# Twelve more warm-up matmuls, and x's transposes between two blocks of weights

## What was changed

Twenty-one warm-up matmuls are issued in place of nine. The four transposes of x come after those of the first block of weights (qu), ahead of those of the second (ku), and no longer after both. On ScalarE and VectorE the moves of ku's halves out of PSUM go behind xn_hi and xn_lo to match.

```diff
-        WARM_UP = 9
+        WARM_UP, KEEP_WARM = 9, 12
@@ tensor
-            for _ in range(WARM_UP):
+            for _ in range(WARM_UP + KEEP_WARM):
                 mm(b_att[:, 0:P], p_last[0][:, 0, :], p_last[0][:, 0, :], start=True, stop=True)
             pe.wait_ge(s["consts_made"], N_CONSTS)
-            for k in range(4):
+            for k in range(2):
                 turn_weights(k)
             pe.wait_ge(s["xn_ready"], 1)
             for t in range(NT):
                 last = nc.tensor.transpose(b_q[:, tile(t)], xn[:, t, :], ident[:, :])
             last.then_inc(s["xt_made"], 1)
+            for k in range(2, 4):
+                turn_weights(k)
             multiply_weights(0)
@@ scalar
             move_weights(0)
-            move_weights(2)
             act.wait_ge(s["xt_made"], 1)
             a(xn_hi[:, :], b_q[:, :], ACT.Copy).then_inc(s["xhi_made"], 1)
+            move_weights(2)
@@ vector
             move_weights(1)
-            move_weights(3)
             dve.wait_ge(s["xhi_made"], 1)
             low_part(xn_lo[:, :], b_q[:, :], xn_hi[:, :]).then_inc(s["xlo_made"], 1)
+            move_weights(3)
```

## The computation

```python
def layer(x):                                   # x: 8 batches, 512 x 128
    x = x + layernorm(attention(layernorm(x), w_qkv, w_out))
    return x + layernorm(ffn(layernorm(x), router, shared, 15 experts))

def attention(x, w_qkv, w_out):
    qu, ku, vu, q, k, v = heads(x @ w_qkv)      # six blocks of 8 heads x 128
    la = where(causal, 0, sigmoid(scale * qu @ ku.T))
    su = la_blocks @ vu_blocks                  # 128 keys each
    scores = where(causal, scale * q @ k.T, -inf) - silu(su)
    return merge(softmax(scores) @ v) @ w_out
```

## The kernel as it stood

| | |
|---|---|
| time, median of 3 runs | 133.93 us (133.31 to 134.25) |
| the profiled execution's own time | 133.96 us |
| its span, slowest core (core 1) | 132.2 us |
| spans of cores 0 to 7 | 131.7, 132.2, 131.9, 131.7, 130.5, 131.8, 130.3, 131.2 us |
| TensorE busy | 121.2 us, 92% |
| VectorE, ScalarE, GpSimd busy | 70%, 67%, 39% |
| DMA requests for q, k and v | handed out between 2.76 and 5.0 us |
| first transpose of weights, cores 0, 2, 4, 5, 6 | 9.18, 9.52, 7.51, 8.69, 7.94 us |

### Its profile

The page is one execution under the profiler, slowest core; times in us unless marked ns, Lnnn a source line. Parts: engine busy times, 40 slices in busy tenths (PEclk is TensorE's granted clock), DMA queues, the critical chain, the costliest instruction groups (busy, mean ns, idle before and its releaser), DMA issues.

```text
span 132.2 us, 2599 instructions; the slowest of 8 cores (130.3 to 132.2 us)
## 1 busy us (share of the span) xinstructions
PE 121.2 (92%) x897; PEld 115.0 (87%) x897; DVE 93.2 (70%) x308; ACT 88.5 (67%) x233; POOL 51.6 (39%) x85
## 2 busy tenths in 40 slices
PE   6629999999999999999999999999999999999920
PEld 6529979988898999999999989998999999999920
DVE  0423697608687889767788789899772698965591
ACT  3003846588867899879795895865968857577600
POOL 6300300340124556547555475516501273258320
PEclk9999999999999999999999999999999999999996
DMA  4799995800000000000000000000000000001001
GB/s 94 134 280 328 298 300 153 246 5 0 0 7 2 0 0 0 5 0 0 0 0 7 0 0 2 0 5 0 2 0 0 5 0 0 0 0 40 7 0 40
DMA packets 7501, 6.49 MB, mean 49 GB/s; under 512 B 544, under 2 KB 6720, under 8 KB 7488
## 3 DMA queue, kind: packets, MB, share of 16 engines
q1 hardware_dynamic: 7488, 6.32, 17.5%
HBM read 6.06 MB, written 0.26 MB: 48 GB/s over the span
## 4 chain that ended last, share of the span: by engine, by line
PE 81%; DMA 6%; DVE 4%; issue 3%; ACT 2%; POOLq 1%; POOL 1%; SPq 0%; DVEq 0%; ACTq 0%
PE bank L497 15%; PE bank L499 15%; PE bank L498 15%; PE bank L746 9%; PE bank L589 6%; DMA work<-in_w_qkv 6%; PE bank L558 5%; PE bank L775 3%; PE bank L792 3%; PE bank L605 2%; DVE wu_lo L1131 2%; PE bank L546 1%; PE bank L568 1%; DVE work L1186 1%; PE bank L714 1%
## 5 line engine op out<-in xcount | busy, mean ns | idle before, releaser
L411 POOL TENSOR_SCALAR work<-work,row_inv 128x512 f32<-128x512 f32 (+3 forms) x32 | 16.9, 533 | 16.8 <-DVE row_inv L1194 16.8
L915 ACT ACTIVATE work<-work,neg_max 128x512 f32<-128x512 f32 (+3 forms) x32 | 17.7, 556 | 8.3 <-DVE neg_max L1186 8.3
L746 PE MATMUL bank<-w,vu 128*128 128x128 f32 x120 | 16.9, 278 | 0.0
L989 ACT ACTIVATE vu<-bank,b 128x256 f32<-128x256 f32 x32 | 14.2, 475 | 4.0 <-PE bank L499 3.9
L1186 DVE CUSTOM_DVE_ANT_0 work<-bank,work 128x512 f32<-128x512 f32 (+3 forms) x32 | 14.9, 482 | 1.8 <-POOL work L402 1.5
L746 PEld LDWEIGHTS bank<-w,vu 128*128 128x128 f32 x120 | 15.2, 191 | 0.2
L1352 DVE SCALAR_TENSOR_TENSOR late<-bank,qu_t,late 128x128 f32<-128x128 f32 x38 | 10.9, 343 | 3.7 <-PE bank L746 3.6
L396 POOL TENSOR_TENSOR rstd<-var_eps,half_power 128x2 f32<-128x2 f32 (+1 forms) x7 | 5.3, 753 | 20.1 <-DVE var_eps L1105 20.0
L1131 DVE TENSOR_TENSOR p_lo<-bank,p_hi 128x384 fp32r<-128x384 f32 (+2 forms) x26 | 12.2, 491 | 1.1 <-ACT p_hi L927 1.0
L589 PE MATMUL bank<-ident,work 128*128 128x128 f32 x80 | 11.7, 275 | 0.0
L402 POOL TENSOR_SCALAR_AFFINE_SELECT work<-work 128x512 f32<-128x512 f32 x8 | 5.1, 637 | 16.4 <-DVE work L1177 16.4
(11 more groups left out here) (165 smaller groups left out, 378.1 us busy)
## 6 DMA issues: line engine op xcount, KB each, us to landing
vu<-in_w_qkv SPq DMA_DIRECT2D x4, 512.0 KB, 11.1
work<-in_w_qkv SPq DMA_DIRECT2D x2, 512.0 KB, 8.7
late<-in_eW SPq DMA_DIRECT2D x1, 960.0 KB
w<-in_eW SPq DMA_DIRECT2D x1, 960.0 KB
late<-in_w_out SPq DMA_DIRECT2D x1, 512.0 KB, 14.7
x_in<-in_x SPq DMA_DIRECT2D x1, 256.0 KB, 3.2
out<-late SPq DMA_DIRECT2D x2, 128.0 KB, 1.8
late<-in_sW SPq DMA_DIRECT2D x1, 64.0 KB
```

The lines of the kernel that those rows point to most:

```text
L411: g.tensor_scalar(probs(u, c), probs(u, c), row_inv[:, c:c + 1], 1.0, ALU.mult, ALU.mult).then_inc(s["row_normed"], 1)
L746: last = mm(YE_BANK[k % len(YE_BANK)][:, tile(t)], hidden[:, e, tile(t)], w2[:, e, :], start=True, stop=True)
L915: a(probs(u, c), probs(u, c), ACT.Exp, bias=neg_max[:, c:c + 1], scale=-1.0, accum_out=row_sum[:, c:c + 1]).then_inc(s["row_exped"], 1)
L989: a(hidden[:, e, 0:w], HID_BANK[k % len(HID_BANK)][:, 0:w], ACT.Relu, bias=b1[:, e:e + 1]).then_inc(s["hid_ready"], 1)
```

## Measured

Change in run time: -0.77%.

| | before | after |
|---|---|---|
| time, median of 13 executions | 134.09 us (133.31 to 134.25) | 133.04 us (132.61 to 133.59) |
| ratio, after to before | | 0.9923, 95% interval 0.9909 to 0.9936 |
| the profiled execution's own time | 133.96 us | 132.70 us |
| its span, slowest core | 132.2 us (core 1) | 130.9 us (core 3) |
| spans of cores 0 to 7 | 131.7, 132.2, 131.9, 131.7, 130.5, 131.8, 130.3, 131.2 | 129.7, 130.7, 130.0, 130.9, 130.2, 130.9, 130.4, 130.7 |

The change makes the kernel 0.77% faster: less than the forecast of 132.6 us (1.0%), and within its range.

The account below looks back on a forecast made before the run. TensorE was taken to set the pace (busy 92% of the span). The first value product coming 1.45 us earlier on core 1, about 1.0 on cores 0 and 2, gives span 132.2 to 130.9 and time 132.6 us, range 131.8 to 133.6.

Parts of the forecast that it names:

- The clock rises during the longer warm-up and survives the gap behind it: TensorE's start: clock up near 5.5 us, warm-up over near 8.1 to 8.5, one microsecond idle should not lose it.
- The end is then set by the landing of k, the fifth block of weights: Before the value products: k lands at 15.0 us, holds back eight transposes (0.95 us); first value product at 16.0, not 17.48.
- From there the gain is kept: From the first value product on: TensorE has almost no idle time, so the 1.45 us (core 1) gain is kept.
- wu_lo (VectorE's low part of vu's weights) ends ahead of k: Split of vu's weights: wu_lo ends near 15.2 us instead of 17.4, before k's transposes are through.
- The splitting of vu's weights keeps its duration: ScalarE and VectorE, from an estimated 11.9 us: wu_hi takes 1.05 us and wu_lo 2.19.
- Cores 0 and 2 would gain 1.0 us and set the end: Cores 0 and 2, which already got the clock earlier, gain about 1.0 us and then set the end.
- Span to 130.9 us, time to 132.6: Whole kernel: the slowest span goes from 132.2 to 130.9 us, and the time to 132.6.
- The way to slower, a warm-up at half pace to its end and 135.7 us: Clock does not rise, warm-up lasts until 10.9 us, everything moves back 1.8 us; slower by over 1%: chance 0.04.

## Looking back

### Why the prediction was right, and where it was off

The main cause of the measured outcome is TensorE's clock. Twenty-one warm-up matmuls, in place of nine, keep the engine at work until 7.5 to 9.0 us, so the clock is at 2.4 GHz when the first weights land. Those transposes then take 1.06 us for eight instead of 1.94, and x's four 0.60 instead of 1.06. With the warm-up alone the ratio to the kernel before was 0.9908 (0.9878 to 0.9938), the same within the intervals as the full change with 0.9923 (0.9909 to 0.9936). With the new order alone (x's transposes between the first two blocks of weights) it was 1.0006 (0.9984 to 1.0029). The gain is smaller than the transposes' own saving, mainly because TensorE then waits for the fifth block of weights, k: 0.88 us on the slowest core.

- **The clock rises during the longer warm-up and survives the gap behind it: right.** The pace doubled at about 4 us on core 0 and at about 7 us on core 1 (forecast near 5.5), and on the other cores in between. The warm-up ended at 7.5 to 9.0 us (forecast 8.1 to 8.5, ahead of the first weights). On core 2 it outlasted their landing, at 7.3 us, and the first transpose came only at 8.27; that core wasn't among the slowest. The gaps before the first transpose were at most 1.0 us in the trace of the full change. Over the traces of all four kernels with 21 warm-up matmuls they went up to 1.88 us, with fast transposes (1.04 to 1.07 us for eight) behind each. With nine matmuls one core had the clock up by the end of the warm-up (3.64 us for what took 4.21 at half pace) and was slow again after 3.19 us without work (1.94 us for eight). A gap of 5.31 us later in the kernel, with w_out loaded ahead of k, lost the clock too. Gaps between these came out either way: fast after 2.48 and 2.92 us, slow soon after 2.54 us. The Trainium skill, "TensorE: Matmul & The Clock Gate", Part 1 (The HAM clock gate), says that the throttled state is the default, that activity releases it and that idleness brings it back. By that rule more warm-up is worth something only if little idle time follows, and these traces agree.
- **The end is then set by the landing of k, the fifth block of weights: right.** The forecast put it at an estimated 15.0 us and the first value product (the first matmul on the split weights of vu) at 16.0. On core 1 the product came at 16.05, and on core 3, the slowest, k landed at 15.43 and the product followed at 16.32. Loading w_out ahead of k moved k's transposes 4.7 us back and the span 6.8 us, of which 2.1 us are the clock, lost in the longer wait. Moving the value products ahead of k's transposes removed the wait.
- **From there the gain is kept: right.** From the first value product to the end of the span it is 114.6 to 114.8 us on the eight cores before and 114.5 to 114.7 after.
- **wu_lo (VectorE's low part of vu's weights) ends ahead of k: right, but the new order wasn't needed for it.** wu_lo was forecast for 15.2 instead of 17.4, and ended at 14.62. The forecast took clock and order together and gave the order no share of its own; none is seen. With x's transposes in the old place, and the longer warm-up, wu_lo ended at 15.35, and k's transposes started at 15.76. The order can matter where k isn't in between: with the value products ahead of k's transposes, wu_lo ended 0.05 us before the first of them.
- **The splitting of vu's weights keeps its duration: wrong.** wu_lo took 1.23 us and not 2.19, as it no longer overlapped xn_t, an operation of GpSimd. This had no effect on the time, since k landed later still.
- **Cores 0 and 2 would gain 1.0 us and set the end: wrong.** Their spans fell by 2.0 and 1.9 us (131.7 to 129.7, 131.9 to 130.0), and cores 3 and 5, which gained 0.8 and 0.9, set it. The forecast span of 130.9 us was core 2's 131.9 less 1.0. That the profiled execution gave 130.9 on other cores is luck.
- **Span to 130.9 us, time to 132.6: right for the profiled execution, 0.4 us too low for the median.** That execution had 130.9 us and 132.70 us. Over all 13 executions the slowest core's span was 130.9 to 131.9 us with a median of 131.3, and the slowest core changed from one execution to another. The term mis-sized is the gain: 1.33 us forecast (133.93 less 132.6), 1.05 measured (134.09 less 133.04). A likely reason is that one core's landings were taken from one trace: k at 15.0 us, where the slowest core of the profiled execution had 15.43. The metric takes the slowest of eight, and that execution was itself the second fastest of 13.
- **The way to slower, a warm-up at half pace to its end and 135.7 us:** it didn't occur. On the eight cores of the full change the pace doubled by about 7 us at the latest, and the warm-up took 6.4 to 7.9 us where half pace throughout would have taken 9.8 (an estimate, from 4.21 us for 18 records).

What stays open: what putting the value products ahead of k's transposes is really worth (ratio 0.9890, 0.9859 to 0.9920), whether the new order helps or costs some tenths of a microsecond on top of the warm-up, which the intervals can't exclude, and why k landed so late behind w_out. No run placed nine warm-up matmuls later, so it isn't shown whether their number or only their end counts.

### What to carry to other kernels

Work that only keeps TensorE busy pays if it reaches close to the first real work. Here gaps of up to 1.88 us were harmless on every core, and the kernel before had 2.2 to 4.2 us. Before counting on faster transposes, look up which transfer lands last ahead of the next join: on core 1 the first 20 transposes took 4.50 us before and 2.38 after, and the 2.1 us saved came out as 1.4 us at the first value product there and 1.05 in the time. With eight cores, take the landings of all of them: the metric is the slowest core, and over the 13 executions each of the eight cores but core 1 was the slowest at least once.

### What the runs showed of the hardware

The same VectorE operation, wu_lo (128 x 1024), took 2.19 us with GpSimd's xn_t beside it in the kernel before (core 1), 1.64 in the kernel with the warm-up alone (core 2) and 1.23 in the full change (core 3), where xn_t was over. Where they overlap it ends at a fixed distance behind GpSimd's operation. With the warm-up alone, timeline of GpSimd on core 2:

```profile
13.00 1.27 POOL L466 TENSOR_TENSOR xn_t<-xn_hi,xn_lo 128x512 f32<-128x512 f32 x1 [6.53 <-DVE xn_lo L1131]
```

It ends at 14.27, and wu_lo at 15.35, 1.08 us later; in the kernel before xn_t ends at 16.35 (15.07 + 1.28) and wu_lo at 17.43, again 1.08 us later. Over the six kernels' traces xn_t and wu_lo overlap by more than 0.15 us on 27 cores, and there the distance is 1.07 to 1.09 us, with durations from 1.25 to 2.19 us. As wu_lo alone takes 1.23 us, VectorE gets only some 0.15 us of it done until GpSimd is through. The Trainium skill, "SBUF — State Buffer", section "SBUF: two separate sides", describes the port pair of the two engines as an exclusive lock for an operation with two SBUF inputs against one of GpSimd that reads SBUF; by that rule wu_lo pays for the rest of xn_t in full, and the traces agree but for those 0.15 us.

The granted clock isn't always to be trusted on this kernel. It was printed as 1.00 from the start on core 1 before the change while eight transposes took 1.94 us, and as 0.50 on other cores at the same pace. When the two disagree, the duration of equal instructions decides.
